# The turn from the token stage to the expert stage: other order on VectorE, an exponential moved to GpSimd as a power, gates spread over two tiles

### Which function is being tuned?

```python
h = concat([cls, patches @ W + b], 1) + pos             # (128, 197, 128)
h = h + s5(layernorm(h))                                # linear recurrence along the tokens
x = layernorm(h)
probs = softmax(x @ w_gating)                           # 6 experts
idx1, gate1, gate2 = argmax(probs), largest, second largest
gate1 = gate1 / (gate1 + gate2 + 1e-9)
out = h + gate1 * w2[idx1] @ gelu(w1[idx1] @ (layernorm(x) * gamma))   # no token is dropped
```

### What does the change do?

VectorE now makes the low part of tile 0 and normalises tile 1 ahead of the last step's moments and choice. The last step's places come inside tile 0, after its second low part; its scaled logits, clipped at -85, after the third; its gates after tile 1. GpSimd makes the exponential as e to the power of the scaled logits, 24 elements a partition, after the scatter of the step before. plan_full runs ahead of the last step's scatter, not behind it. ScalarE has no part in the last step.

```diff
@@ ScalarE, between the stages
             turned_high(0, 0)
-            step(NQ + 3, (NQ + 2) % U)
             act.activation(warm[:], zeros[:, 0:1], ACT.Gelu)
@@ VectorE, step(m, q)
+                    if m == NQ + 3:
+                        turned_low(0, 0)
+                        normalise(1, 1, 0, range(TJ))
+                        r_stats(range(n3))
+                        r_aggr()
+                        r_top()
+                        r_below()
+                        r_key()
+                        r_keytop()
+                        r_chosen()
+                        return
...
-                if isinstance(m, int) and m == NQ + 3:
-                    r_top()
-                    r_below()
-                    r_key()
-                    r_keytop()
-                    r_chosen()
-                    turned_low(0, 0)
-                    normalise(1, 1, 0, range(TJ))
-                    r_shift()
-                    r_scaled()
-                else:
-                    for f in late:
-                        f()
+                for f in late:
+                    f()
@@ VectorE, behind the steps
-            dve.wait_ge(base_ready, NQ + 1)
-            dve.tensor_copy(base_i[:], base[0:1, 0, :]).then_inc(ends_ready, 1)
+            def last_places():
+                dve.wait_ge(rank_ready, last_k)
...
+                dve.tensor_reduce(dest[:, last_q, :], listed_at[:], AX, ALU.max).then_inc(dest_ready, 1)
+                dve.wait_ge(base_ready, last_k)
+                dve.tensor_copy(base_i[:], base[0:1, 0, :]).then_inc(ends_ready, 1)
+            def last_shift():
+                dve.wait_ge(rs2_ready, last_k)
...
+                dve.tensor_scalar(scaled[:], scaled[:], -85.0, None, ALU.max).then_inc(last_scaled, 1)
+            def last_gates():
+                dve.wait_ge(last_exp, 1)
+                dve.tensor_reduce(exp_sum[:], expd[:], AX, ALU.add).then_inc(sum_ready, 1)
...
+                dve.reciprocal(last_rows[:, :, R_GATE], gate_den[:]).then_inc(gate_ready, 1)
@@ VectorE, tile(k, v, g)
                 low(k, v, 1)
+                if fixed and k == 0:
+                    last_places()
                 low(k, v, 2)
+                if fixed and k == 0:
+                    last_shift()
...
+                if fixed and k == 1:
+                    last_gates()
@@ GpSimd, step(m, q)
                 if exists(d):
+                    if isinstance(m, int) and d == NQ:
+                        plan_full()
                     scatter(m, q, d)
+                if isinstance(m, int) and m == NQ + 3:
+                    pool.wait_ge(last_scaled, 1)
+                    tt(expd[:], euler[:], scaled[:], ALU.pow).then_inc(last_exp, 1)
@@ GpSimd, between the stages
-            plan_full()
             for_tiles(pool, store_tile)
```

More of the change, by code:

```diff
@@ L12 @@
+import math
 from contextlib import ExitStack
@@ L162, in build @@
         expd = sb("expd", [128, TQ, E])
+        euler = sb("euler", [128, TQ, E])
         exp_sum = sb("exp_sum", [128, TQ])
@@ L262, in build @@
             sem("scaled_ready"), sem("exp_ready"), sem("sum_ready"), sem("others_ready"), sem("second_ready"))
+        last_scaled, last_exp, last_one = sem("last_scaled"), sem("last_exp"), sem("last_one")
         one_ready, den_ready, gate_ready = sem("one_ready"), sem("den_ready"), sem("gate_ready")
@@ L881, in _ @@
             dve.memset(half_t[:], -0.5)
+            dve.memset(euler[:], math.e)
             for ahead in (prefix, prefix_h, used_e, first_e):
@@ L1293, in _ @@
                     step(m, q)
-            dve.wait_ge(base_ready, NQ + 1)
-            dve.tensor_copy(base_i[:], base[0:1, 0, :]).then_inc(ends_ready, 1)
+            last_q, last_k = slot(NQ + 2, 3), NQ + 1
+            last_rows = rows[:, last_q]
+            def last_places():
+                dve.wait_ge(rank_ready, last_k)
+                dve.wait_ge(base_ready, last_k - 1)
+                tt(place[:], ps_rank[:, 0:TQ * E].rearrange("p (t e) -> p t e", e=E),
+                   base[:, 0, :].rearrange("p (o e) -> p o e", o=1).broadcast_to([128, TQ, E]), ALU.add)\
+                    .then_inc(place_ready, 1)
+                dve.wait_ge(place_ready, last_k)
+                tt(base[:, 0, :], base[:, 0, :], ps_rank[:, TQ * E:(TQ + 1) * E], ALU.add).then_inc(base_ready, 1)
+                tt(listed_at[:], place[:], chosen[:, 0:TQ, :], ALU.mult).then_inc(at_ready, 1)
+                dve.wait_ge(at_ready, last_k)
+                dve.tensor_reduce(dest[:, last_q, :], listed_at[:], AX, ALU.max).then_inc(dest_ready, 1)
+                dve.wait_ge(base_ready, last_k)
+                dve.tensor_copy(base_i[:], base[0:1, 0, :]).then_inc(ends_ready, 1)
@@ new lines, in last_shift @@
+            def last_shift():
+                dve.wait_ge(rs2_ready, last_k)
+                dve.scalar_tensor_tensor(out=last_rows[:, :, R_NM], in0=mv2[:, :, 0], scalar=-1.0,
+                                         in1=last_rows[:, :, R_RS], op0=ALU.mult, op1=ALU.mult).then_inc(nmr2_ready, 1)
+                dve.wait_ge(below_ready, last_k)
+                tt(scaled[:], below[:], bc_e(last_rows[:, :, R_GRS], TQ), ALU.mult).then_inc(scaled_ready, 1)
+                dve.wait_ge(scaled_ready, last_k)
+                dve.tensor_scalar(scaled[:], scaled[:], -85.0, None, ALU.max).then_inc(last_scaled, 1)
@@ new lines, in last_gates @@
+            def last_gates():
+                dve.wait_ge(last_exp, 1)
+                dve.tensor_reduce(exp_sum[:], expd[:], AX, ALU.add).then_inc(sum_ready, 1)
+                dve.scalar_tensor_tensor(out=others[:], in0=chosen[:, 0:TQ, :], scalar=0.0, in1=expd[:],
+                                         op0=ALU.is_equal, op1=ALU.mult).then_inc(others_ready, 1)
+                dve.wait_ge(sum_ready, last_k)
+                dve.tensor_scalar(gate_one[:], exp_sum[:], GATE_EPS, 1.0, ALU.mult, ALU.add).then_inc(last_one, 1)
+                dve.wait_ge(others_ready, last_k)
+                dve.tensor_reduce(second[:], others[:], AX, ALU.max).then_inc(second_ready, 1)
+                dve.wait_ge(last_one, 1)
+                dve.wait_ge(second_ready, last_k)
+                tt(gate_den[:], gate_one[:], second[:], ALU.add).then_inc(den_ready, 1)
+                dve.wait_ge(den_ready, last_k)
+                dve.reciprocal(last_rows[:, :, R_GATE], gate_den[:]).then_inc(gate_ready, 1)
@@ L1510, in plan_halves @@
                 last.then_inc(plan_ready, 1)
+            iters = [None]
+            for q in range(U):
+                step(q + 1, q)
+            with pool.Fori(1, NQ // U) as i:
+                first = i * U
+                iters[0] = i * (16 * TQ)
+                for q in range(U):
+                    step(first + (q + 1), q)
+            for m in range(NQ + 1, LAST + 1):
+                step(m, (m - 1) % U)
             def store_tile(k, v, g):
```

### Where does the old version spend its time?

How to read it: one execution, slowest core, us unless ns; L and a number is a source line. 1 busy time by engine, 2 the same in 40 slices (tenths; PEclk the granted TensorE clock), 3 DMA queues, 4 the chain that set the end, 5 groups by cost and what they waited for, 6 DMA issues and landing times.

```text
span 849.3 us, 21475 instructions
## 1 busy us (share of the span) xinstructions
PE 813.3 (96%) x6076; PEld 756.1 (89%) x6076; DVE 676.7 (80%) x2995; ACT 465.5 (55%) x1044; POOL 635.6 (75%) x762
## 2 busy tenths in 40 slices
PE   6999999999999999999999789999999999999991
PEld 6999999999999999999999667888888888888891
DVE  5687888888788788878888868887888888788871
ACT  2344344334443443344335267878877887888781
POOL 0267877878877878887788778878777777777764
PEclk8999999999999999999999889999999999999996
DMA  7436445444445444444540554668787887878660
GB/s 240 158 131 197 174 147 168 186 159 165 160 177 174 144 177 162 171 146 177 187 143 26 162 119 156 224 231 301 264 284 268 281 286 248 294 257 298 228 242 9
DMA packets 69120, 163.94 MB, mean 193 GB/s; under 512 B 10380, under 2 KB 44680, under 8 KB 55745
## 3 DMA queue, kind: packets, MB, share of 16 engines
q1 hardware_dynamic: 55398, 136.67, 47.2%
q0 software_dynamic: 12960, 26.26, 9.4%
q10 hardware_dynamic: 704, 0.40, 0.2%
HBM read 77.48 MB, written 28.84 MB: 125 GB/s over the span
## 4 chain that ended last, share of the span: by engine, by line
PE 86%; DVE 4%; POOL 4%; issue 3%; DMA 1%; ACT 1%; SPq 0%; POOLq 0%; DVEq 0%; ACTq 0%
PE ps_h L517 20%; PE ps_oo L539 6%; PE ps_bu L600 5%; PE ps_oo L542 5%; PE ps_oo L541 5%; PE ps_h L518 5%; PE ps_oo L653 4%; PE ps_oo L650 4%; PE ps_oo L651 4%; PE ps_ut L575 3%; PE ps_bu L605 3%; PE ps_rank L682 2%; PE ps_h L673 2%; PE ps_bu L653 2%; PE ps_bu L651 2%
## 5 line engine op out<-in xcount | busy, mean ns | idle before, releaser
L1522 POOL DMA_INDIRECT out<-xm,place_i x208 | 242.2, 1165 | 68.5 <-issue 52.2
L1357 POOL DMA_INDIRECT lists<-rows,dest x197 | 199.1, 1011 | 57.3 <-issue 47.3
L789 ACT ACTIVATE u_b<-h_b,nmr,rs 128x128 f32<-128x128 f32 x197 | 81.3, 483 | 253.2 <-DVE nmr L1182 253.2
L517 PE MATMUL ps_h<-wm,xm 128*128 128x128 f32 x1568 | 208.5, 276 | 5.2 <-DMA wt<-pos 5.2
L517 PEld LDWEIGHTS ps_h<-wm,xm 128*128 128x128 f32 x1568 | 192.5, 193 | 5.4 <-issue 5.4
L1315 DVE TENSOR_TENSOR hidden<-xm,hidden 128x512 fp32r<-128x512 f32 x156 | 103.4, 690 | 59.5 <-ACT xm L863 59.5
L1341 POOL TENSOR_TENSOR rows<-ve,half_t 128x8 f32<-128x8 f32 (+1 forms) x50 | 82.1, 1642 | 4.2
L518 PE MATMUL ps_h<-wt,xt 81*128 81x128 f32 x392 | 76.0, 275 | 0.0
L653 PE MATMUL ps_oo<-hidden,w_t 128*128 128x512 f32 x176 | 70.2, 399 | 1.0 <-DVE hidden L1315 0.9
L650 PE MATMUL ps_oo<-hidden,w_t 128*128 128x512 f32 x176 | 70.0, 398 | 0.0
L651 PE MATMUL ps_oo<-hidden,w_t 128*128 128x512 f32 x176 | 69.4, 394 | 0.0
(11 more groups left out here) (283 smaller groups left out, 2187.7 us busy)
## 6 DMA issues: line engine op xcount, KB each, us to landing
w_t<-w_all SPq DMA_DIRECT2D x55, 1024.0 KB, 5.0
xm<-x_main SPq DMA_DIRECT2D x49, 1024.0 KB
xm<-lists SPq DMA_DIRECT2D x44, 264.0 KB, 5.8
xt<-x_tail SPq DMA_DIRECT2D x49, 152.0 KB
out<-xm,place_i POOLq DMA_INDIRECT x208
lists<-rows,dest POOLq DMA_INDIRECT x197, 3.5
raw<-w SPq DMA_DIRECT2D x12, 256.0 KB, 6.1
xm<-lists SPq DMA_DIRECT2D x16, 132.0 KB
```

The lines of the kernel that those rows point to most:

```text
L517: pe.matmul(ps_h[:, rows_t], xm[:, XSLOT[q], c, rows_t], wm[:, c, :], start=(c == 0), stop=False)
L789: last = act.activation(u_b[:, t, :], h_b[:, XSLOT[slot(q, 1)], t, :], ACT.Identity, bias=nmr1[:, t:t + 1], scale=rs1[:, t:t + 1])
L1357: pool.indirect_dma_start(out=lists, out_offset=bass.IndirectOffsetOnAxis(ap=dest[:, qs, t:t + 1], axis=0), in_=rows[:, qs, t, R_H:R_H + L ...
L1522: pool.indirect_dma_start(out=out, out_offset=bass.IndirectOffsetOnAxis(ap=place_i[:, v, j:j + 1], axis=0), in_=res[:, v, j, :], in_offset ...
```

### How long did it take before?

| what | value |
|---|---|
| time, median of 3 | 850.11 us |
| the profiled execution's own time, and its span | 851.14 us, 849.3 us |
| TensorE, VectorE, ScalarE, GpSimd busy | 96%, 80%, 55%, 75% |
| chain that ended last: TensorE, VectorE, GpSimd | 86%, 4%, 4% |
| granted TensorE clock, 487 to 489 us; 490.0 to 494.5; 496.5 to 500 | 1.00; 0.50; 1.00 |
| TensorE busy, 487 to 490.5 us; 490.5 to 492.5; 520 to 540 | 0.30 of 3.5; 1.99 of 2; 20.00 of 20 |

### What was expected?

The prediction took GpSimd, without slack up to 549 us, as the bound: 4.2 + 1.8 - 1.5 = 4.5 us later there, the turn's 3.5 us becoming a wait; slower by about 4 us, 854.2 us, range 850.6 to 857.6.

### Faster or slower?

New time over old: 1.0079, so slower.

The changed kernel took 857.74 us (median of 4 runs, 857.23 to 860.08) against 850.03 us for the kernel before: 1.0079 times as long, 95% interval 1.0059 to 1.0100. On another chip it took 856.22 against 850.87 us, 1.0065 times (1.0053 to 1.0077). It is slower, by 5 to 8 us. The profiled execution took 857.23 us, with a span of 855.4 us.

What follows compares the result with a forecast made beforehand.

Steps and rivals of the forecast that it cites:

- The turn gains 3.5 us, 4 at best: At the turn, making tile 0's low part first starts TensorE's matmul near 488.2 instead of 490.51; 3.5 us gained in all.
- the shorter idle time would save the stretch at half clock: At the turn, TensorE's shorter idle may also save part of the stretch at clock 0.50; counted within the 3.5 us.
- GpSimd arrives 4.5 us later: At 549 us GpSimd is late by the power's 4.2 us plus 1.8 for later moments, less a 1.5 us gap.
- The power was put at 4.2 us: On GpSimd, the added power over 24 elements takes about 4.2 us, by the rows for 8 and 4 elements.
- the last moments were put 1.8 us later: At the turn, the last moments come 1.8 us later, behind the low part and the normalise.
- The gain becomes a wait for a result buffer at 549 us: VectorE already waits 0.53 us for GpSimd at 549.35; with GpSimd 4.5 us later, the turn's gain becomes a wait there.
- the rows of tile 6 as a second wait that overlaps: Tile 6's load goes out some 6 us later, TensorE wants it 3.5 us earlier and idles, overlapping the other wait.
- Slower by about 4 us: Whole kernel: slower by about 4 us; chance 0.74 for slower by over 0.2%.
- GpSimd's lack of slack only up to 549 us: From 497.82 GpSimd works almost without a gap, so work added before VectorE's wait at 549.35 delays the end.

### Why the prediction had the direction and the reason right and the size too small

- **The main cause.** GpSimd's queue sets the end of the changed kernel. From the scatter at the turn to the last store at 844.98 us it works without a gap over 0.31 us; the change put a power of 4.40 us into it and started it later, so the first store began 4.75 us later (6.33 less the 1.58 that the execution was late already). The gaps of 5.2 us that the queue had near its end in the kernel before were large enough to take this up, but the stores run longer after the change and used them. With four stores near the end left out and everything else kept, the changed kernel took 852.66 us, 1.0002 of the kernel before (0.9985 to 1.0018), though VectorE still stood 5.83 us at tile 6. With the power alone taken out it took 853.23 us, 1.0023 times, so even then the earlier start of TensorE gained nothing; with the power alone added to the kernel before, 858.75 us, 1.0067 times.
- **The turn gains 3.5 us, 4 at best: the gain came, and was 4.6.** TensorE's idle time there fell from 3.21 to 0.80 us. That the shorter idle time would save the stretch at half clock held too: the granted clock stayed at 1.00 (2.4 GHz) from 485 to 520 us, where before it was 0.50 (1.2 GHz) from 490 to 496.5 us.
- **GpSimd arrives 4.5 us later: held, 4.75 at the first store.** The power was put at 4.2 us from the powers of 4 and 8 elements and took 4.40; the last moments were put 1.8 us later and came 1.55 later (492.11 against 488.98 us, less the 1.58).
- **The gain becomes a wait for a result buffer at 549 us: the wrong place in this kernel.** The prediction had the rows of tile 6 as a second wait that overlaps. They came first: their load left 6.2 us later (7.74 less 1.58; about 6 was forecast), VectorE stood 6.03 us and TensorE 5.66, the clock was at half from about 526.6 to 533.5 us (a mean of 0.66 over 525 to 530 and of 0.88 over 533 to 535), and no buffer was waited for any more. With the power moved behind the scatter that lists the last rows, the rows' wait was 0.58 us, the buffer's 6.74, and the time the same within the noise, 856.34 beside 856.22 us. So both waits are the same GpSimd delay, shown at whichever comes first.
- **Slower by about 4 us: the right way, too small.** Measured were 7.7 us between the medians, 0.1 us above the top of the range (6.7 us by the ratio of 1.0079), and 5.4 us on another chip. The prediction looked at GpSimd's lack of slack only up to 549 us and put what follows at nothing. It lasts almost to the end. In the kernel before, the first store of tile 5 begins 24.7 us behind the start of its combine, VectorE's making of the tile's results (560.45 against 535.79), that of tile 45 2.2 us behind: the queue empties just in time.

```profile
795.35 0.16 DVE L1301 CAST place_i<-xm 128x4 uint32<-128x4 f32 x1
797.51 1.09 POOL L1522 DMA_INDIRECT out<-xm,place_i  x1 [1.22 <-DVE xm L1304]
```

  After, it is 24.3 us behind at tile 5 (564.51 against 540.19) and still 8.4 at tile 45:

```profile
798.64 0.16 DVE L1344 CAST place_i<-xm 128x4 uint32<-128x4 f32 x1
807.03 1.32 POOL L1575 DMA_INDIRECT out<-xm,place_i  x1 [0.30 <-issue]
```

  The lag is equal behind the stop at tile 6, so the stop had passed the whole delay on to TensorE; then the queue no longer emptied, though tile 45's combine began only 3.3 us later than before. In this execution 5.2 us of longer stores (247.4 against 242.2 us for the 208) just used up the gaps, and the last store came 4.5 us later (6.09 less the 1.58), nearly what the first one was late. In a second traced execution of the changed kernel, one of 859.93 us where the median is 856.22, the stores took 250.2 us, 8.0 more, and the last one came 7.6 us later by the same reckoning. So in these two executions what came on top of the forecast goes with the length of the stores, which the prediction left as it was.
- **What stays open.** A store took 1.189 us on average in the first of these executions and 1.165 before, and 1.20 to 1.22 in every other traced execution with changed GpSimd work. The lengthening lies in stores that overlap one of the VectorE instructions with two inputs that make the low parts (hidden<-xm,hidden and hidden<-raw,hidden): 122 of them took 1.33 us on average, against 126 at 1.28 in the kernel before; the 86 that overlap none took 0.98, against 82 at 0.99. Whether these instructions stretch the stores, and why more so after the change, was not isolated, and the kernel before was profiled once.

The Trainium skill, page "Perfetto Trace Analysis", section "Identifying the Most-Contended Engine", ranks VectorE, ScalarE and GpSimd by occupancy. By occupancy GpSimd comes behind VectorE here, 75% of the span against 79, and 176.12 of 220 us between 560 and 780 us against 180.92. The trace agrees only once the 0.30 us in front of each of the 145 instructions there is counted, which is no busy time: 176.12 + 145 x 0.30 = 219.6 of 220 us.

### What carries over to other kernels?

An engine whose instructions follow each other with the same short gap (0.30 us on GpSimd here) is full, whatever its busy share says; follow it to the end of the kernel before giving it even 4 us of work. A wait that disappears may only have handed its time to the next wait on the same late engine, so look for the engine that is late rather than for the wait. A gain on TensorE is kept only if the engine that drains its results can drain them earlier too.

### What did the runs show of the hardware?

- A power on GpSimd cost 4.21 to 4.43 us over 24 elements a partition, a subtraction of the same tiles 0.34 us and less.
- An indirect store took 0.97 us in and just behind VectorE's stop at tile 6 (nine in a row from 522.56 us), and up to 2.01 us beside VectorE's work, as in this stretch of the kernel after:

```profile
554.38 1.28 DVE L1358 TENSOR_TENSOR hidden<-xm,hidden 128x512 fp32r<-128x512 f32 x2
554.50 2.01 POOL L1575 DMA_INDIRECT out<-xm,place_i  x1 [0.31 <-DVE xm L1347]
```

  The Trainium skill, page "SBUF — State Buffer", section "Who interferes with whom", says that VectorE and GpSimd share a port pair, and that a VectorE instruction with two inputs in that memory contends with a GpSimd one that reads it. The trace fits that: all 52 stores of over 1.3 us in the kernel after overlap such an instruction, as the two rows do, and no store that overlaps none took over 1.17 us. No run here took such an instruction away, so the cause isn't shown.
